# Attention of a language-model tower: v as the weight in column halves, o transposed and turned back, sums from the accumulator, mask found a row ahead

## The diff under test

Four things change in `attention_stage`:

- **Values.** v (128 keys x 64 columns) becomes the weight and pT the moving operand, 256 columns (two query tiles) at a time. Key tiles 0 and 1 accumulate into partitions 0 to 63 of one bank, `oT_ps`, key tiles 2 and 3 into partitions 64 to 127. pT is laid out so that the two query tiles of a half lie side by side.
- **Turning back.** ScalarE copies `oT_ps` to `oT`, and TensorE multiplies each 128 x 128 tile of it, as weight, with `both` (two stacked 64 x 64 identities), which adds the halves and gives o with the queries on partitions. For the first half of a row this is done after the second scores of the next row, for the second half one row later still.
- **Sums.** The exponent instructions write the sums of the exponents through their accumulator (`accum_out`) to `den`; v has no column of ones. The reciprocal and the two mask products move from `finish` to `invert`, a row earlier.
- **Mask.** `find_mask` of row r+1 is placed at the end of VectorE's row r; before, that of row r stood in the middle of row r, behind `finish(r - 2)`.

```diff
@@ -1792,16 +1792,19 @@
         xT = sb("xT", [P, S])
         qT = [sb(f"qT{k}", [P, S]) for k in range(2)]
         kT = [sb(f"kT{k}", [P, S]) for k in range(2)]
-        v = [sb(f"v{k}", [P, T, D + 1]) for k in range(2)]
+        v = [sb(f"v{k}", [P, T, D]) for k in range(2)]
         mask = [sb(f"mask{k}", [P, T, 2]) for k in range(2)]
         mx, bias = sb("mx", [P, T]), sb("bias", [P, T])
         p = [sb(f"p{m}", [P, S]) for m in range(T)]
-        pT = [sb(f"pT{m}", [P, T, P]) for m in range(T)]
-        factor = sb("factor", [P, T])
+        pT = [sb(f"pT{i}", [P, T, 2, P]) for i in range(HALVES)]
+        den = [sb(f"den{k}", [P, T]) for k in range(2)]
+        oT = sb("oT", [P, S])
+        both = sb("both", [P, D])
+        factor = [sb(f"factor{k}", [P, T]) for k in range(2)]
         o = sb("o", [P, T, D])
         s_ps = [bank(f"s_ps{k}") for k in range(2)]
         pT_ps = [bank(f"pT_ps{k}") for k in range(2)]
-        o_ps = [bank(f"o_ps{k}") for k in range(2)]
+        oT_ps, o_ps = bank("oT_ps"), bank("o_ps")
         xk_ps, qv_ps = bank("xk_ps"), bank("qv_ps")
 
         loaded, set_up, folded = sem("loaded"), sem("set_up"), sem("folded")
@@ -1813,13 +1816,16 @@
         v_ps_ready, v_ready, mask_ready = sem("v_ps_ready"), sem("v_ready"), sem("mask_ready")
         s_ready, mx_ready, bias_ready, p_ready = sem("s_ready"), sem("mx_ready"), sem("bias_ready"), sem("p_ready")
         pT_ps_ready, pT_ready, o_ready, o_taken = sem("pT_ps_ready"), sem("pT_ready"), sem("o_ready"), sem("o_taken")
+        oT_ps_ready, oT_ready = sem("oT_ps_ready"), sem("oT_ready")
+        factor_step, factor_ready = sem("factor_step"), sem("factor_ready")
         pool_passed, pe_passed = sem("pool_passed"), sem("pe_passed")
         block = ctx.enter_context(nc.Block())
         LOADS = 14
-        SET_UP = 4
+        SET_UP = 2
         FOLDED = 6
         LN_STEPS = 3
-        END_STEPS = 5
+        END_STEPS = 2
+        FACTOR_STEPS = 2
         full, twice = [P, T, D], [P, T, 2, D]
 
         def row_of_H(r):
@@ -1861,8 +1867,6 @@
         def _(pool):
             nc.gpsimd.memset(half[:], -0.5).then_inc(set_up, 1)
             nc.gpsimd.memset(xT[:], 1.0).then_inc(set_up, 1)
-            for k in range(2):
-                nc.gpsimd.memset(v[k][:], 1.0).then_inc(set_up, 1)
             pool.wait_ge(set_up, SET_UP)
             with pool.Fori(0, B) as r:
                 wait_all(pool, pool_passed, (var_ready, r + 1))
@@ -1891,32 +1895,50 @@
             def copy_v(r, k):
                 act.wait_ge(v_ps_ready, r + 1)
                 for h, ps in enumerate((qv_ps, xk_ps)):
-                    last = nc.scalar.copy(alternate(v[k][:], h)[:, :, 0:D], v_of(ps)[:, 0:T // 2, 0:D])
+                    last = nc.scalar.copy(alternate(v[k][:], h), v_of(ps)[:, 0:T // 2, 0:D])
                 last.then_inc(v_ready, 1)
 
             def turned(h, i):
                 act.wait_ge(pT_ps_ready, h + 1)
                 for j in range(2):
-                    last = nc.scalar.copy(pT[2 * i + j][:], pT_ps[j][:].rearrange("p (t q) -> p t q", t=T))
+                    last = nc.scalar.copy(pT[i][:, :, j, :], pT_ps[j][:].rearrange("p (t q) -> p t q", t=T))
                 last.then_inc(pT_ready, 1)
 
-            def exponents(h, i):
+            def copy_oT(h, i):
+                act.wait_ge(oT_ps_ready, h + 1)
+
+                if not (isinstance(h, int) and h < HALVES):
+                    act.wait_ge(o_ready, h - 1)
+                cols = slice(2 * i * P, (2 * i + 2) * P)
+                nc.scalar.copy(oT[:, cols], oT_ps[:, cols]).then_inc(oT_ready, 1)
+
+            def exponents(r, k, i):
+                h = r * HALVES + i
+                if i == 0 and not (isinstance(h, int) and h < 2 * HALVES):
+
+                    act.wait_ge(factor_ready, r - 1)
                 for j in range(2):
                     m = 2 * i + j
                     act.wait_ge(bias_ready, h * 2 + (j + 1))
-                    last = nc.scalar.activation(p[m][:], s_ps[j][:], ACT.Exp, bias=bias[:, m:m + 1], scale=SCALE)
+                    last = nc.scalar.activation(p[m][:], s_ps[j][:], ACT.Exp, bias=bias[:, m:m + 1], scale=SCALE,
+                                                accum_out=den[k][:, m:m + 1])
                 last.then_inc(p_ready, 1)
 
             def one_row(r, k, number=None):
                 h = r * HALVES
                 if number != 0:
                     turned(h - 1, 1)
-                exponents(h, 0)
+                exponents(r, k, 0)
                 if number != B - 1:
                     copy_xT(r + 1)
+                if number != 0:
+                    copy_oT(h - 2, 0)
+                if number != B - 1:
                     copy_qk(r + 1, 1 - k)
                 turned(h, 0)
-                exponents(h + 1, 1)
+                exponents(r, k, 1)
+                if number != 0:
+                    copy_oT(h - 1, 1)
                 if number != B - 1:
                     copy_v(r + 1, 1 - k)
 
@@ -1925,6 +1947,8 @@
             copy_v(0, 0)
             rows(act, one_row)
             turned(B * HALVES - 1, 1)
+            for i in range(2):
+                copy_oT(B * HALVES - 2 + i, i)
 
         @block.vector
         def _(dve):
@@ -1942,7 +1966,8 @@
             for h in range(2):
                 rows_h = wvo[h * D:h * D + F, D:D + 2]
                 st.then(nc.vector.tensor_tensor(rows_h, rows_h, first_last[h * D:h * D + F], ALU.subtract))
-            assert st.n == FOLDED + 2
+            st.then(nc.vector.tensor_tensor(both[:], net.ident[:, 0:D], net.ident[:, D:2 * D], ALU.add))
+            assert st.n == FOLDED + 3
 
             def centre(r):
                 st = Steps(dve, ln_step, r * LN_STEPS)
@@ -1982,15 +2007,20 @@
                     last = nc.vector.tensor_scalar(alternate(mask[k][:], h), v_of(ps)[:, 0:T // 2, D:D + 2], 0.0, None, ALU.not_equal)
                 last.then_inc(mask_ready, 1)
 
+            def invert(r, k):
+                st = Steps(dve, factor_step, r * FACTOR_STEPS)
+                dve.wait_ge(mask_ready, r + 1)
+                dve.wait_ge(p_ready, r * HALVES + (HALVES + 1))
+                st.then(nc.vector.reciprocal(factor[k][:], den[k][:]))
+                st.then(nc.vector.tensor_tensor(factor[k][:], factor[k][:], mask[k][:, :, 0], ALU.mult))
+                nc.vector.tensor_tensor(factor[k][:], factor[k][:], mask[k][:, :, 1], ALU.mult).then_inc(factor_ready, 1)
+
             def finish(r, k):
                 st = Steps(dve, end_step, r * END_STEPS)
-                ops = v_of(o_ps[k])
-                dve.wait_ge(o_ready, r + 1)
-                dve.wait_ge(mask_ready, r + 1)
-                st.then(nc.vector.reciprocal(factor[:], ops[:, :, D]))
-                st.then(nc.vector.tensor_tensor(factor[:], factor[:], mask[k][:, :, 0], ALU.mult))
-                st.then(nc.vector.tensor_tensor(factor[:], factor[:], mask[k][:, :, 1], ALU.mult))
-                nc.vector.tensor_tensor(o[:], ops[:, :, 0:D], factor[:].unsqueeze(2).to_broadcast(full), ALU.mult).then_inc(o_taken, 1)
+                ops = o_ps[:, 0:T * D].rearrange("p (t d) -> p t d", t=T)
+                dve.wait_ge(o_ready, r * HALVES + HALVES)
+                dve.wait_ge(factor_ready, r + 1)
+                nc.vector.tensor_tensor(o[:], ops, factor[k][:].unsqueeze(2).to_broadcast(full), ALU.mult).then_inc(o_taken, 1)
                 st.then(nc.vector.tensor_tensor(row_of_H(r), row_of_H(r), bo[:].unsqueeze(1).to_broadcast(full), ALU.add))
                 dve.wait_ge(o_taken, r + 1)
                 st.then(nc.vector.tensor_tensor(row_of_H(r), row_of_H(r), o[:], ALU.add))
@@ -1999,22 +2029,27 @@
                 h = r * HALVES
                 more = number not in (B - 2, B - 1)
                 biases(h, 0)
-                if number not in (0, 1):
-                    finish(r - 2, k)
-                find_mask(r, k)
+                if number != 0:
+                    invert(r - 1, 1 - k)
                 if more:
                     centre(r + 2)
                     variance(r + 2)
+                if number not in (0, 1):
+                    finish(r - 2, k)
                 biases(h + 1, 1)
                 if more:
                     normalise(r + 2)
+                if number != B - 1:
+                    find_mask(r + 1, 1 - k)
 
             for r in range(2):
                 centre(r)
                 variance(r)
                 normalise(r)
                 dve.wait_ge(xn_ready, r + 1)
+            find_mask(0, 0)
             rows(dve, one_row)
+            invert(B - 1, (B - 1) % 2)
             for r in (B - 2, B - 1):
                 finish(r, r % 2)
 
@@ -2025,7 +2060,7 @@
             pe.wait_ge(folded, 2)
             nc.tensor.matmul(qv_ps[:, 0:D], wv2[:].rearrange("p a d -> p (a d)"), wo[:], start=True, stop=True).then_inc(wvo_ps_ready, 1)
             pe.wait_ge(wvo_ready, 1)
-            pe.wait_ge(folded, FOLDED + 2)
```

(44 more changed lines are left out.)

## The program it belongs to

```python
h = h + _L1_attn_ref(_layernorm(h, axis=-1), Wq, bq, Wk, bk, Wv, bv, Wo, bo)

def _L1_attn_ref(src, Wq, bq, Wk, bk, Wv, bv, Wo, bo):   # src: 32 x 512 x 64, f32
    q = src @ Wq.T + bq
    k = src @ Wk.T + bk
    v = src @ Wv.T + bv
    mask = ((q[:, :, 0] != 0) & (k[:, :, 0] != 0))[:, :, None]
    scores = jnp.einsum('bid,bjd->bij', q, k) / math.sqrt(64)
    scores = jnp.where(mask, scores, jnp.float32(-1000000000.0))
    prob = jax.nn.softmax(scores, axis=-1)
    prob = jnp.where(mask, prob, 0.0)
    out = jnp.einsum('bij,bjd->bid', prob, v)
    return out @ Wo.T + bo
```

## Where the time went without the edit

| | us |
|---|---|
| median of 3 runs | 6073.47 |
| the profiled execution's own time | 6072.17 |
| its span in the profile | 6070.1 |
| PE busy in the span | 5038.7 (83%) |
| PE busy in 4960 to 5060 us, inside the attention | 82.98 of 100 |
| DVE busy in the same stretch | 45.05 of 100 |
| ACT busy in the same stretch | 46.17 of 100 |

### Its profile

How to read it: one execution, slowest core, us unless ns; L and a number is a source line. 1 busy time by engine, 2 the same in 40 slices (tenths; PEclk the granted TensorE clock), 3 DMA queues, 4 the chain that set the end, 5 groups by cost and what they waited for, 6 DMA issues and landing times. The chain is left out here.

```text
span 6070.1 us, 77836 instructions
## 1 busy us (share of the span) xinstructions
PE 5038.7 (83%) x18444; PEld 2339.5 (39%) x18444; DVE 4628.2 (76%) x6458; ACT 3617.9 (60%) x5566; POOL 3847.5 (63%) x2071
## 2 busy tenths in 40 slices
PE   4488888888888588888888888249999788699998
PEld 4233333333333233333333333014444456444443
DVE  7499999999999599999999999644444344455564
ACT  3577777777776577777777776124444344344444
POOL 5599999999999499999999999630000000022222
PEclk7699999999999799999999999669999787799999
DMA  8133333332333133333332333000000000000000
GB/s 219 55 97 97 97 93 101 97 97 88 104 97 98 54 96 97 94 97 99 98 97 90 103 97 98 30 18 0 0 0 0 1 0 0 11 5 6 5 5 7
DMA packets 195376, 386.78 MB, mean 64 GB/s; under 512 B 42169, under 2 KB 43386, under 8 KB 187095
## 3 DMA queue, kind: packets, MB, share of 16 engines
q1 hardware_dynamic: 195286, 385.74, 20.8%
HBM read 374.64 MB, written 11.01 MB: 64 GB/s over the span
## 5 line engine op out<-in xcount | busy, mean ns | idle before, releaser
L611 POOL TENSOR_TENSOR m_dBu<-m_dtu,m_Bs 128x1024 f32<-128x1024 f32 x1024 | 2385.7, 2359 | 125.3 <-DMA m_Bs<-m_b_rows 101.9
L872 DVE TENSOR_TENSOR_SCAN m_hs<-m_dA,m_dBu 128x512 f32<-128x512 f32 x2048 | 2366.0, 1204 | 103.2 <-POOL m_dBu L611 74.2
L754 ACT ACTIVATE m_dA<-m_dt,m_decay 128x512 f32<-128x512 f32 x2048 | 1367.1, 686 | 741.4 <-DVE m_hs L872 740.3
L1008 PE MATMUL m_Y<-m_hC,ident 128*128 128x512 f32 x3072 | 1541.5, 626 | 46.0 <-DVE m_yg L889 46.0
L1430 ACT ACTIVATE f_hid<-f_h_ps 128x1024 f32<-128x1024 f32 x512 | 525.0, 1026 | 695.2 <-PE f_h_ps L1703 685.7
L881 DVE TENSOR_TENSOR m_hC<-m_hs,m_Cb 128x1024 f32<-128x1024 f32 x768 | 918.5, 1196 | 12.5 <-PE m_Cb L994 5.9
L1008 PEld LDWEIGHTS m_Y<-m_hC,ident 128*128 128x128 f32 x3072 | 601.9, 198 | 533.9 <-issue 444.0
L1703 PE MATMUL f_h_ps<-f_xc,f_w1s 64*128 64x512 f32 x2048 | 662.2, 681 | 0.1
L1574 DVE TENSOR_TENSOR f_xc<-f_xT,f_c_ps 128x512 f32<-128x512 f32 x384 | 263.5, 686 | 500.4 <-PE f_c_ps L1694 487.5
L622 POOL TENSOR_TENSOR m_hC_pool<-m_hs,m_Cs 128x1024 f32<-128x1024 f32 x256 | 604.1, 2360 | 4.2 <-PE m_Y L1015 4.2
L994 PE MATMUL m_Cb<-m_parts,m_pick 96*128 96x512 bf16 x768 | 301.1, 392 | 310.8 <-DVE m_hC L881 310.5
(11 more groups left out here) (253 smaller groups left out, 7120.0 us busy)
## 6 DMA issues: line engine op xcount, KB each, us to landing
m_Bs<-m_b_rows SPq DMA_DIRECT2D x1024, 256.0 KB, 3.2
m_Cs<-m_c_rows SPq DMA_DIRECT2D x64, 1024.0 KB, 4.7
ids<-in_id_syscall SPq DMA_DIRECT2D x16, 512.0 KB
ids<-in_id_opcode SPq DMA_DIRECT2D x16, 512.0 KB
ids<-in_id_event SPq DMA_DIRECT2D x16, 256.0 KB
ids<-in_id_fault SPq DMA_DIRECT2D x16, 256.0 KB
ids<-in_id_transition SPq DMA_DIRECT2D x16, 256.0 KB
kept_h<-h SPq DMA_DIRECT2D x16, 256.0 KB, 6.2
```

The lines of the kernel that those rows point to most:

```text
L611: nc.gpsimd.tensor_tensor(dBu[n % RING][:], dtu[:], Bs[n % LOADED][:].unsqueeze(1).to_broadcast([P, NC, S]), ALU.mult).then_inc(dbu_ready, 1)
L754: nc.scalar.activation(dA[:, i % SLOTS, :], dt[k][:, c, :], ACT.Exp, scale=decay[:, c, n:n + 1]).then_inc(da_ready, 1)
L872: nc.vector.tensor_tensor_scan(hs[n % RING][:, c, :], dA[:, i % SLOTS, :], dBu[n % RING][:, c, :], 0.0, ALU.mult, ALU.add).then_inc(scan_d ...
L1008: last = nc.tensor.matmul(Y[:, c, :], net.ident[:], hC[place[n] % 2][:, c, :], start=(n == BY_VECTOR[0]), stop=False)
```

## Timing with the edit

The kernel now needs 1.7% less time.

The changed kernel takes 5975.23 us (median of 4 runs, 5968.52 to 5979.23), against 6074.44 us for the kernel before in the same comparison: ratio 0.9834, 95% interval 0.9817 to 0.9851. That is 99 us or 1.7% less. The profiled execution took 5968.52 us, span 5966.6 us.

What follows compares the result with a forecast made beforehand. TensorE's instruction order was taken to bound the attention stage. 2.2 us a row less 0.6 us charged left 1.6 us, 50 us for 32 rows; with 25 us for the clock, 75 us: 5998 us, range 5970 to 6035 us.

Steps and rivals of the forecast that it cites:

- The wait for the mask goes, and the projections then start behind the copy of xT: Attention row: finding the mask a row ahead removes TensorE's 2.61 us idle; projections could start near 5002.3, not 5004.54 us.
- the earlier start of the projections: Attention row: q and k projections start sooner once the mask wait is gone, about 2.2 us a row.
- the clock 0.9 us a row: Attention: shorter idle keeps the clock up in some rows; half of nearly 2 us counted, 25 us in all.
- 0.6 us for turning back and the accumulator: Attention row: charge for TensorE's turning back (0.5 us estimated) plus ScalarE's oT copies and accumulator reading, together 0.6 us.
- The value products gain nothing by themselves: Attention: sixteen old value products take 1.90 us; eight experts' records of the same column-half scheme take 1.94 us.
- The slower case, the column halves one after the other: Value products' halves run in sequence, adding about 3.8 us of TensorE a row against 2.2 won; near 6120 us; slower 0.03.

## Afterwards

### Why the prediction was right, and which terms were mis-sized

**The main cause.** Before the change TensorE stood still for 2.61 us in a row until VectorE had found the mask. Behind that idle its granted clock fell in most rows to 0.50, the 1.2 GHz level, so that the next products took nearly twice as long. With only the mask found a row ahead the kernel took 5959.5 us against 6072.8 us, 113 us less; the whole change took 99 us off (6074.4 to 5975.2 us). The larger part is the clock: with the wait kept and four useless products put into it, the kernel took 5990.6 us, 82 us less than before, at a clock of 0.98 in the attention instead of 0.79. The mask alone is another 31 us below that (5959.5 against 5990.6 us): it takes the wait away too, but leaves some rows at the lower clock (0.93 over the attention).

**The wait for the mask goes, and the projections then start behind the copy of xT.** This was forecast and is so. After the change the projections start at 4969.66 us, 0.14 us after the copy ends at 4969.52 us. The Trainium skill's "TensorE: Matmul & The Clock Gate", section "What's actually happening", says that "the default state is throttled, and activity releases the throttle". The trace agrees: the granted clock has the levels 0.50 and 1.00, and filling the idle raised its mean from 0.79 to 0.98.

**The sizes of the gains.** The prediction gave the earlier start of the projections 2.2 us a row, the clock 0.9 us a row, and charged 0.6 us for turning back and the accumulator: 2.5 us a row, 75 us in all. Measured from one row's first row maximum to that of the next, the mean row is 12.25 us against 15.51 us, 3.26 us less. This is where the prediction missed, and why 5998 us was forecast and 5975 us measured. Rows whose clock stayed at 1.00 separate the terms. One such row each of the kernel before, with only the mask moved, with the mask moved and the accumulator read, and of the whole change:

```profile
4969.19:4981.73 12.54, 9.84 (x73) 7.36 (x74) 7.09 (x21) 7.14 (x14) 1.20 (x2) 1.00 0.00 0
```

```profile
4998.53:5009.57 11.04, 9.66 (x73) 7.44 (x74) 7.14 (x21) 7.01 (x14) 1.20 (x2) 1.00 0.00 0
```

```profile
5026.01:5037.42 11.41, 9.66 (x73) 7.45 (x74) 7.23 (x22) 7.30 (x18) 1.20 (x2) 1.00 0.00 0
```

```profile
4965.03:4976.88 11.85, 9.06 (x65) 5.59 (x66) 7.11 (x21) 7.91 (x20) 1.25 (x2) 1.00 0.00 0
```

- The wait by itself is 12.54 - 11.04 = 1.50 us a row, not 2.2 us. The 2.2 us were read from a row in which the value products in front of the projections already ran partly at the lower clock (2.82 us, where they take 1.96 us in the row from 4969.19 us), so they held some of the clock's cost.
- The clock cost 15.51 - 12.54 = 2.97 us a row before and 12.25 - 11.85 = 0.40 us after, so it gave back 2.57 us, not 0.9 us. This is the term that was far too small, for two reasons. Projections, scores and transposes took 5.23 us at the lower clock (5004.54 to 5009.77 us) and 2.85 us at the upper (4975.14 to 4977.99 us in the row from 4969.19 us), 2.4 us more and not nearly 2 us, and the value products' part came on top. And the clock came back in most rows, not half of them. The value products, the projections and the next value products of the row from 4969.19 us:

```profile
4973.25 1.96 PE L2078 MATMUL a_o_ps<-a_v,a_pT 128*128 128x65 f32 x16
4975.14 0.69 PE L2043 MATMUL a_qv_ps<-a_xT,a_wq 64*128 64x512 f32 x1
...
4977.99 1.90 PE L2078 MATMUL a_o_ps<-a_v,a_pT 128*128 128x65 f32 x16
```

- The other three parts together cost 11.85 - 11.04 = 0.81 us a row at the same clock, not 0.6 us.

For the 31 row lengths that is 46 us for the wait and 80 us for the clock, less 25 us for the rest: 101 us, by which the time from the first to the last row maximum fell (486.0 to 385.1 us). The start was taken too large and the clock too small, so the errors partly cancelled. The prediction's own 0.9 us a row would also have made 29 us for 32 rows, where it counted 25 us.

**The value products gain nothing by themselves.** The conclusion holds, its reason did not, and that it held is luck. To price a half of the new value products at 1.9 us, eight instruction records of products in the experts' stage were set equal in column work to the eight of a half, but those move 512 columns each and these 256; a half takes 1.08 us, not 1.9 us, and the two column halves do run side by side. The Trainium skill's "TensorEngine Tiling (Array Packing)", section "When to Use Tiling", gives an LHS free dimension of 64 as 2x column tiling. The trace agrees: the eight records of 256 columns take 1.08 us, where the eight records of 248 columns against full-width weights that were put into the wait took 1.84 us. TensorE's busy time for values and turning back went from 153.9 to 69.4 + 39.9 = 109.3 us; with the mask alone moved the old form took 121.3 us, so most of that fall is the clock. None of it shortens a row once the mask is early: with the value products carried out twice the kernel took 5969.9 us against 5975.2 us, and a row at full clock 11.86 us against 11.85 us. They lie beside ScalarE's exponents and copies.

**What the added work costs.** From the first to the last row maximum the whole change takes 385.1 us where the mask alone takes 369.7 us: 15.4 us or 0.5 us a row, because the 0.81 us come with a higher mean clock (0.96 against 0.93). The accumulator readings are 0.37 us of the 0.81 us, as the kernel with the mask moved and the accumulator read shows (11.41 against 11.04 us). The other 0.44 us is mostly turning back. From the second scores of a row to the next scores it is 4.50 us with the mask alone and 5.12 us with the whole change (4970.59 to 4975.71 us). In it the transposes of p start 0.99 us after the scores with the mask alone and 1.48 us after them behind the turning back, and the time from the first exponents to the next scores, which holds two accumulator readings, grows from 1.43 to 1.60 us.

**The slower case, the column halves one after the other at near 6120 us, did not come.** The halves overlap, and even double value products fitted into the gaps. Its price of 3.8 us a row came from the same misread records: by the 1.84 us above, an estimate for a half done one after the other is 1.9 us, what the old form took.

So the mask's new place is the whole gain, and the other parts together give a little back. With all of them but the mask's place the kernel took 6025.5 us, 47 us less than before; with the mask early the same parts cost 16 us by the medians (5975.2 against 5959.5 us). Those two come from different comparisons, with ratios to before of 0.9834 (0.9817 to 0.9851) and 0.9814 (0.9798 to 0.983), whose intervals overlap; the 0.81 us a row at equal clock is the firmer reading. That the other parts were worth more while the wait existed fits the trace (the turning back lay in the wait, the shorter values ran at the lower clock, and the mean row shrank while the one row at full clock did not), but was not tried part by part.

### What to carry to other kernels

Where TensorE waits once in every round, read the granted clock of the windows behind the wait before pricing it: here a 2.6 us idle cost 1.5 us a row by itself and 3.0 us through the clock. Rows of the same kernel that kept the upper clock separate the two. A cheap probe is to fill the idle with useless products into unused PSUM columns; if the kernel gets faster, the clock is the price. And before making an engine's work cheaper, double it: if the time stays, the work is off the path, and what the cheaper form adds on the path is pure cost.

### What the runs showed of the hardware that was not expected

- More work made the kernel faster: four products added in the wait took 82 us off. Doubled value products may have done the same in small: in the profiled executions the clock was 0.99 instead of 0.96 and the attention took 375.3 instead of 385.1 us, but the medians, 5969.9 and 5975.2 us, do not separate the two kernels.
- The length of an idle time alone does not tell whether the clock falls. In the kernel before, the same 2.61 us of idle stand in a row that kept 1.00 throughout (the row of 12.54 us from 4969.19 us) and in the one of 5001.33 us, behind which the clock fell to 0.50:

```profile
4972.79 0.63 PE L2038 MATMUL a_xk_ps<-ident,a_xn 128*128 128x128 f32 x4 [2.61 <-issue]
```

With the whole change 1.79 us and 0.99 us of idle in a row left it at 1.00 in the rows shown. With the mask alone it was 0.50 in a window of 3.20 us that began about 1 us after an idle of 1.29 us:

```profile
4990.30:4991.30 1.00, 1.00 (x4) 0.52 (x6) 0.60 (x2) 0.00 (x0) 0.17 (x1) 0.91 0.00 0
4991.30:4994.50 3.20, 3.20 (x12) 1.66 (x9) 1.15 (x2) 1.07 (x2) 1.03 (x2) 0.50 0.00 0
```

- Nor does TensorE's busy share: 82% of the stretch before at a clock of 0.79, 77% after at 0.96. What decides it stays open here.
- An exponent instruction with a sum is two instructions on ScalarE. The reading takes 0.21 us, of which 0.09 us shows between one exponent instruction and the next (0.67 us with it; without it two take 1.28 us together and one 0.70 us, so 0.58 us). All four readings of a row lie on its path: 0.37 us a row at the upper clock.
